# Spreading the split of the aggregation weights over 128 partitions in a fused AdaLN and FFN kernel

## The chip, the cores and the metric

One NeuronCore of a Trainium2 chip runs the whole kernel. The metric is the device time of one execution in microseconds (us), the median over runs. Before the change it is 1108.17 us, from 3 runs between 1107.98 and 1109.0.

## What is computed

The input x is 128 samples of 64 channels by 1024. Two layers follow each other, each with a residual. The change lies in the conditioning of layer 0, which is cut to this:

```python
h = gelu(cond @ W0 + b0)                 # cond is 128 x 128
h = gelu(h @ W1 + b1)
att = softmax(h @ W2 + b2)               # 128 samples x 8 experts
agg_w = einsum('bk,koi->boi', att, weight)   # one 64 x 64 matrix for each sample
agg_b = att @ bias_k
x0 = einsum('boi,bih->boh', agg_w, x) + agg_b
x = x + x0 @ (A @ B.T).T + bias          # rank 128
# layer 1: grouped convolution over 9 taps plus context,
# then x + y @ W_up.T + the LoRA of the expert with the largest gate
```

Only the eight rows of `weight` with `bias_k` beside them (8 x 4160 numbers, called wkx in the kernel) and the softmax `att` matter here.

## The kernel before, in words

The samples are worked off in 32 steps of four. Everything but the set-up is a loop over these steps (`it` in lines 1632 to 1680), and each engine has its instructions written out in a fixed order: `block.sync` (SP, nearly all DMAs), `block.gpsimd` (POOL, constants and set-up), `block.scalar` (ACT), `block.vector` (DVE) and `block.tensor` (PE). Semaphores alone tie them together, for example `d_wk` (a load has landed), `g_wk` (POOL has done a piece), `v_wk` (DVE has done a piece). No planner moves anything: an engine that waits holds up all that stands behind it.

Products are made in the type fp32r. To keep accuracy, an operand is split into a high part (a cast to fp32r) and a low part (the operand minus its high part), and three products are added: high by high, high by low, low by high. For the aggregation the three products are put into one matmul by stacking: 24 rows are 3 parts of 8 experts. `ats` (128 x 24) holds the attention's three parts side by side and is transposed to `atsT` (24 x 128); `wks` (24 x 4160) holds the three parts of the weights.

The way to this matmul before the change:

- SP loads `pack` (the conditioning's weights), then `wkr`, which is wkx three times over on 24 rows, then two pieces of x, `Br` (matrix B), `ccs`, `fsB`, `ebb`, `Ar`, the taps, the bias, `Wcr`, `Wsr` (lines 366 to 383). Line 384, `x0()`, waits for the aggregation's results to be copied out of PSUM.
- POOL makes constants, among them `low` (0 on rows 0 to 15, 1 on rows 16 to 23), and casts the first two quarters of `wkr` into `wkh` (lines 442, 443). ACT casts the other two (lines 699, 700), behind the softmax's exponential and ahead of the cast of B.
- DVE makes the softmax (lines 1134 to 1146) and then `wks` in four quarters (line 1153), each as `wkr * low - wkh`: minus the high part on rows 0 to 15 and the low part on the last 8. `ats` has minus the high part on its first 8 columns to match. Between the first and the second quarter DVE copies `atsT` out of PSUM (line 1157).
- PE runs eight matmuls of 24 x 512 (`agg_`, line 1488), two for each quarter of `wks`, then `agb_small` (line 1505) and `agb_first` (line 1509) for the bias, `bsum` (lines 1496, 1499; sums of B), `cond` (line 1517; the context) and then the first product with x, `unit_u` (line 1314).
- ACT and DVE copy the eight results to `stage` (`evac`); ACT's queue sends four samples of it to `agg` (line 653). DVE then goes on with B's low part (line 1074), and later waits for `cond` (line 1103) and for the first `v` (line 848).

The lines that hold the aggregation on PE:

```python
def agg_(c):
    pe.wait_ge(v_wk, c // 2 + 1)
    if c == 0:
        pe.wait_ge(v_mlp, 8)
    if c == 7:
        pe.wait_ge(a_ag, 1)
    pe.matmul(AGB[c][:, :], atsT[:, :], wks[:, 512 * c:512 * c + 512], start=True, stop=True).then_inc(p_ag, 1)
```

Of the kernel before, what the change touches and what calls it, by code (L numbers as in the profile page):

```python
# [5 lines left out]
C = 64  # L6
# [22 lines left out]

WO = [0, 2, 1, 3, 4, 5, 6]  # L30


def adaln_ffn(nc, xT, xP, mlp, wkx, Bd, Ad, biasP, ccT, fsX, Td, Wcd, Wsd, Ld, ebias, out):
    fp32 = mybir.dt.float32
    f32r = mybir.dt.float32r
    ALU = mybir.AluOpType
# [7 lines left out]
    with ctx:  # L44
# [3 lines left out]
        def sb(name, shape, dt=fp32):  # L48
            size = 4
            for n in shape[1:]:  # L50
                size *= n
            place[name] = place[""]
            place[""] += (size + 31) // 32 * 32
            assert place[""] <= nc.sbuf_usable_end, (name, place[""], nc.sbuf_usable_end)
            return nc.alloc_sbuf_tensor_at(name, shape, dt, offset=place[name])

        def over(name, base, shape, start=0, dt=fp32):
            return nc.alloc_sbuf_tensor_at(name, shape, dt, offset=place[base] + 4 * start)

        Wsh = sb("Wsh", [128, 7, 4, HW], f32r)  # L60
# [24 lines left out]
        wts = sb("wts", [128, E])  # L85
        low = sb("low", [128, 1])

# [17 lines left out]
        yh = sb("yh", [128, 7, 4, 128], f32r)  # L105
# [27 lines left out]
        att = small[:, 672:680]  # L133
        atn = small[:, 680:688]
# [6 lines left out]
        atsT = over("atsT", "Xh", [24, 128], 1056, f32r)  # L141
        wkr = over("wkr", "yh", [24, C * C + C])
        wks = over("wks", "yh", [24, C * C + C], 0, f32r)
# [6 lines left out]
        BW = 4 * HW  # L150
# [8 lines left out]
        y0 = over("y0", "Wsh", [128, 2, 4, 128], 6 * BW)  # L159
        wkh = over("wkh", "Wsh", [24, C * C + C], 4 * BW, f32r)  # L160
        Lr = over("Lr", "Wsl", [96, L], 5 * BW)

        def sem(name):
            return ctx.enter_context(nc.semaphore(name))

        g_con, g_wk, g_cc = (sem(n) for n in ("g_con", "g_wk", "g_cc"))
        d_mlp, d_wk, d_b, d_a, d_bi, d_cc, d_fs, d_t, d_l, d_eb = (
            sem(n) for n in ("d_mlp", "d_wk", "d_b", "d_a", "d_bi", "d_cc", "d_fs", "d_t", "d_l", "d_eb"))
        d_wc = [sem(f"d_wc{k}") for k in range(2)]
        d_w11, d_w12, d_w22, d_w21 = (sem(n) for n in ("d_w11", "d_w12", "d_w22", "d_w21"))  # L170
# [6 lines left out]
        p_u, p_tu, p_v, p_o, p_p, p_c, p_m, p_zt, p_dl = (sem(n) for n in ("p_u", "p_tu", "p_v", "p_o", "p_p", "p_c", "p_m", "p_zt", "p_dl"))  # L177
        a_mlp, a_wk, a_b, a_ag, a_a, a_t, a_l, a_wc, a_w = (sem(n) for n in ("a_mlp", "a_wk", "a_b", "a_ag", "a_a", "a_t", "a_l", "a_wc", "a_w"))
        a_txh, a_u, a_tu, a_vh, a_xr, a_xs, a_bi, a_pc, a_yh, a_cp, a_zt = (
# [6 lines left out]
        AGB = (M[0], M[1], M[2], G, H, F[0], F[1], M[0])  # L186

        def wkc(j):
            return slice(1024 * j, 1024 * j + (1024 if j < 3 else 1088))

# [70 lines left out]
        def _(sp):  # L261
# [48 lines left out]
            def load_agg1(b):  # L310
# [4 lines left out]
                             stage[4 + b:5 + b, :].rearrange("p (i o) -> p i o", i=C)).then_inc(d_gg, 16)  # L315

            def w12():
                sp.dma_start(Wsr[:, 3], Wsd[1]).then_inc(d_w12, 16)
# [50 lines left out]
            load_xT(0, 1)  # L369
            sp.dma_start(Br[:, :, :], Bd).then_inc(d_b, 16)  # L370
            sp.dma_start(ccs, ccT).then_inc(d_cc, 16)
            sp.dma_start(fsB[:, :], fsX).then_inc(d_fs, 16)
# [57 lines left out]
        @block.gpsimd  # L430
        def _(pool):
            pool.memset(ident[:, :], 0.0).then_inc(g_con, 1)
            pool.memset(low[:, :], 1.0).then_inc(g_con, 1)
            pool.wait_ge(g_con, 1)
            pool.affine_select(out=ident[:, :], in_=ident[:, :], compare_op=ALU.not_equal,
                               fill=1.0, base=0, pattern=[[-1, 128]], channel_multiplier=1).then_inc(g_con, 1)
            pool.wait_ge(g_con, 2)
            pool.affine_select(out=low[:, 0:1], in_=low[:, 0:1], compare_op=ALU.is_ge, fill=0.0, base=-16,
                               pattern=[[0, 1]], channel_multiplier=1).then_inc(g_con, 1)
            pool.memset(agg[:, :, :], 0.0).then_inc(g_con, 1)  # L440
            pool.wait_ge(d_wk, 16)
            pool.tensor_copy(wkh[:, wkc(0)], wkr[:, wkc(0)]).then_inc(g_wk, 1)
            pool.tensor_copy(wkh[:, wkc(1)], wkr[:, wkc(1)]).then_inc(g_wk, 1)
            pool.memset(onesr[:, :].bitcast(fp32), 1.0).then_inc(g_con, 1)
            for i in range(E):
                pool.memset(wts[:, i:i + 1], float(E - i)).then_inc(g_con, 1)
            pool.wait_ge(d_cc, 16)
            pool.tensor_copy(ccX[:, :, :, :], ccs.rearrange("p (g c) -> p g c", g=NG).unsqueeze(2).broadcast_to([128, NG, 8, 16])).then_inc(g_cc, 1)

        @block.scalar  # L450
        def _(act):
            def copy(dst, src):
                return act.activation(dst, src, ACT.Copy)  # L453
# [193 lines left out]
            def gg(b):  # L647

                act.wait_ge(v_ag, 2)
                act.wait_ge(a_ag, 6)  # L650
                act.wait_ge(g_con, 5)
                h, t = b % 2, b // 2
                act.dma_start(agg[64 * h:64 * h + 64, t, 64 * h:64 * h + 64],
                              stage[b:b + 1, :].rearrange("p (i o) -> p i o", i=C)).then_inc(d_gg, 16)
# [42 lines left out]
            act.activation(atn, att, ACT.Exp, bias=nmx, accum_out=ssum).then_inc(a_mlp, 1)  # L697
            act.wait_ge(d_wk, 16)
            copy(wkh[:, wkc(2)], wkr[:, wkc(2)]).then_inc(a_wk, 1)
            copy(wkh[:, wkc(3)], wkr[:, wkc(3)]).then_inc(a_wk, 1)  # L700
            act.wait_ge(d_b, 16)
# [129 lines left out]
        def _(dve):  # L831
# [298 lines left out]
            def zc0():  # L1130
                dve.wait_ge(d_eb, 16)
                zc(0)

            dve.wait_ge(p_mlp, 3)
            dve.tensor_tensor(att, F[2][:, 384:392], b2s, ALU.add).then_inc(v_mlp, 1)
# [4 lines left out]
            dve.wait_ge(v_mlp, 3)  # L1140
            dve.tensor_scalar(att, atn, rs, None, ALU.mult).then_inc(v_mlp, 1)
            dve.wait_ge(v_mlp, 4)
            dve.tensor_copy(ats[:, 16:24].bitcast(f32r), att).then_inc(v_mlp, 1)
            dve.wait_ge(v_mlp, 5)
            dve.tensor_tensor(ats[:, 8:16].bitcast(f32r), ats[:, 16:24], att, ALU.subtract).then_inc(v_mlp, 1)
            dve.tensor_scalar(ats[:, 0:8].bitcast(f32r), ats[:, 16:24], -1.0, None, ALU.mult).then_inc(v_mlp, 1)
            dve.wait_ge(g_con, 4)
            for j in range(4):
                if j < 2:
                    dve.wait_ge(g_wk, j + 1)  # L1150
                else:
                    dve.wait_ge(a_wk, j - 1)
                dve.scalar_tensor_tensor(out=wks[:, wkc(j)], in0=wkr[:, wkc(j)], scalar=low[0:24, 0:1], in1=wkh[:, wkc(j)].bitcast(fp32),
                                         op0=ALU.mult, op1=ALU.subtract).then_inc(v_wk, 1)
                if j == 0:
                    dve.wait_ge(p_mlp, 4)
                    dve.tensor_copy(atsT[:, :], M[0][0:24, 0:128]).then_inc(v_mlp, 1)

# [143 lines left out]
        def _(pe):  # L1302
# [179 lines left out]
            def agg_(c):  # L1482
                pe.wait_ge(v_wk, c // 2 + 1)
                if c == 0:
                    pe.wait_ge(v_mlp, 8)
                if c == 7:
                    pe.wait_ge(a_ag, 1)
                pe.matmul(AGB[c][:, :], atsT[:, :], wks[:, 512 * c:512 * c + 512], start=True, stop=True).then_inc(p_ag, 1)

            def bsum():  # L1490

                pe.wait_ge(a_ag, 2)
                pe.wait_ge(a_b, 1)
                pe.wait_ge(g_con, 6)
                for c in range(8):
                    pe.matmul(M[2][:, 64:66], Bh[:, c, :], onesr[:, 0:2], start=c == 0, stop=False)
                pe.wait_ge(v_b, 1)
                for c in range(8):
                    last = pe.matmul(M[2][:, 64:66], Bl[:, c, :], onesr[:, 0:2], start=False, stop=c == 7)
                last.then_inc(p_cs, 1)  # L1500
# [24 lines left out]
            pe.matmul(F[2][:, 384:392], h2, W2s, start=True, stop=True).then_inc(p_mlp, 1)  # L1525
            pe.wait_ge(g_con, 3)
            pe.wait_ge(v_mlp, 7)
            pe.transpose(M[0][0:24, 0:128], ats[:, :], ident[:, :]).then_inc(p_mlp, 1)
# [159 lines left out]
def laid_out(np, x, cond, fside, W0, b0, W1, b1, W2, b2, wk, bias_k, A, B, fbias, cw, ccw, Wup, gate, ebias, loA, loB):  # L1688
# [12 lines left out]
    wkx = np.concatenate([wk.reshape(8, C, C).transpose(0, 2, 1).reshape(8, C * C), bias_k], axis=1)  # L1701
    wkx = np.concatenate([wkx, wkx, wkx], axis=0)
    Bd = B.reshape(8, 128, RK).transpose(1, 0, 2)
# [38 lines left out]
```

## Time and profile before

| What | us |
|---|---|
| Median of 3 runs | 1108.17 |
| Lowest and highest run | 1107.98, 1109.0 |
| Span of the profiled execution, first to last instruction | 1106.9 |
| PE busy | 1080.5 (98%) |
| DVE busy | 912.0 (82%) |
| ACT busy | 605.8 (55%) |
| POOL busy | 4.6 |

The profile shows one execution. Its own time is its span of 1106.9 us and what lies around the first and the last instruction; the median of the runs stands 1.27 us over that span. PE and its weight loads (PEld) overlap, and matmuls are pipelined, so a busy PE says how little it waits and not how fast it works. "SPq" and "ACTq" are those engines' DMA issues. In a timeline row the bracket gives how long the engine had been idle and what released it.

### The profile page before, as it was taken

Reading aid. Unit: us, or ns where it says so; the run is one execution under the profiler, and the core shown is the slowest. Engines: PE = TensorE matmul, PEld = TensorE weight load, DVE = VectorE, ACT = ScalarE, POOL = GpSimd, SP = SyncE. Lnnn points to the kernel's source line nnn. Section 1 sums busy time; section 2 is a strip of 40 time slices with the busy share of each in tenths; the row PEclk is TensorE's granted clock in tenths of the full one; section 3 lists DMA queues with packets and bytes.
Section 4 is the critical chain, followed back from the end, with each engine's and each line's share of the span. In section 5 each row is a group of like instructions: output and inputs, shape, how many; then the busy total and the mean of one; then the engine's idle time right before and its main releaser. Section 6 shows DMA issues by size and latency. Waiting matters only on the chain.

```text
span 1106.9 us, 19141 instructions
## 1 busy us (share of the span) xinstructions
PE 1080.5 (98%) x7020; PEld 1049.8 (95%) x7020; DVE 912.0 (82%) x1670; ACT 605.8 (55%) x1243; POOL 4.6 (0%) x17
## 2 busy tenths in 40 slices
PE   6699999999999999999999999999999999999998
PEld 4589999999999999999999999999999999999998
DVE  6999888878888888887887887887887887888774
ACT  5765555655565555565554565554565555555441
POOL 1000000000000000000000000000000000000000
PEclk9799999999999999999999999999999999999999
DMA  9755444455444545445455444546444545543421
GB/s 342 221 133 151 136 113 122 148 155 143 136 115 112 147 152 150 134 115 121 136 150 158 128 112 123 139 145 160 130 117 114 142 142 161 133 125 92 107 58 77
DMA packets 118481, 152.03 MB, mean 137 GB/s; under 512 B 21885, under 2 KB 92285, under 8 KB 118237
## 3 DMA queue, kind: packets, MB, share of 16 engines
q1 hardware_dynamic: 116660, 148.36, 48.7%
q10 hardware_dynamic: 1728, 2.46, 0.7%
q8 instruction: 56, 0.92, 0.3%
q14 instruction: 37, 0.30, 0.1%
HBM read 80.87 MB, written 35.95 MB: 106 GB/s over the span
## 4 chain that ended last, share of the span: by engine, by line
PE 91%; DVE 4%; DMA 1%; ACT 1%; issue 1%; SPq 1%; ACTq 0%; DVEq 0%
PE M L1445 40%; PE H L1445 9%; PE G L1445 9%; PE F L1394 8%; PE F L1344 8%; PE F L1315 3%; PE F L1316 2%; PE F L1314 2%; PE M L1379 2%; PE G L1379 2%; PE M L1480 2%; SPq L355 1%; DMA Xr<-x 1%; PE F L1331 1%; PE F L1332 1%
## 5 line engine op out<-in xcount | busy, mean ns | idle before, releaser
L1445 PE MATMUL M<-Wsh,yh 128*128 128x384 f32 x896 | 308.3, 344 | 0.8 <-DVE yl L976 0.8
L1445 PE MATMUL M<-Wsl,yh 128*128 128x384 f32 x896 | 302.6, 338 | 0.0
L1445 PE MATMUL M<-Wsh,yl 128*128 128x384 f32 x896 | 302.3, 337 | 0.0
L925 DVE STREAM_TRANSPOSE yr<-F 128x512 f32<-128x512 f32 x126 | 90.2, 716 | 110.7 <-PE F L1394 110.7
L1445 PEld LDWEIGHTS M<-Wsh,yh 128*128 128x128 f32 x896 | 168.5, 188 | 4.4 <-DVE yl L976 1.1
L1445 PEld LDWEIGHTS M<-Wsl,yh 128*128 128x128 f32 x896 | 168.8, 188 | 2.7
L1445 PEld LDWEIGHTS M<-Wsh,yl 128*128 128x128 f32 x896 | 168.2, 188 | 0.0
L453 ACT ACTIVATE yh<-yr 128x1024 fp32r<-128x1024 f32 (+1 forms) x127 | 120.3, 948 | 20.1 <-DVE yr L940 14.9
L554 ACT ACTIVATE F<-G,cbX 128x128 f32<-128x128 f32 x252 | 70.4, 342 | 81.7 <-PE G L1379 81.7
L554 ACT ACTIVATE F<-M,cbX 128x128 f32<-128x128 f32 x260 | 72.6, 342 | 63.4 <-PE M L1379 63.4
L453 ACT ACTIVATE F<-biasb 128x512 f32<-128x512 f32 x124 | 74.5, 601 | 43.4 <-DVE yr L925 42.7
L868 DVE TENSOR_TENSOR x<-F,x 128x512 f32<-128x512 f32 x124 | 82.5, 685 | 0.7
L453 ACT ACTIVATE zst<-M 96x128 fp32r<-96x128 f32 x32 | 8.8, 276 | 132.9 <-PE M L1462 132.9
L836 DVE TENSOR_TENSOR xTl<-xTr,xTh 128x1024 fp32r<-128x1024 f32 x64 | 78.0, 1218 | 0.0
L1445 PE MATMUL G<-Wch,yh 128*128 128x292 f32 x256 | 76.5, 299 | 0.7 <-DVE yl L959 0.6
L1394 PE MATMUL F<-Xh,Th 128*128 128x256 f32 x256 | 75.2, 294 | 1.7 <-DVE Xl L910 1.0
L1445 PE MATMUL G<-Wcl,yh 128*128 128x292 f32 x256 | 76.2, 297 | 0.0
L1445 PE MATMUL H<-Wcl,yh 128*128 128x292 f32 x256 | 76.1, 297 | 0.0
L1445 PE MATMUL G<-Wch,yl 128*128 128x292 f32 x256 | 76.0, 297 | 0.0
L1445 PE MATMUL H<-Wch,yh 128*128 128x292 f32 x256 | 76.0, 297 | 0.0
L1445 PE MATMUL H<-Wch,yl 128*128 128x292 f32 x256 | 76.0, 297 | 0.0
L902 DVE TENSOR_TENSOR Xl<-Xd,Xh 128x1024 fp32r<-128x1024 f32 x62 | 75.5, 1218 | 0.0
(199 smaller groups left out, 2529.9 us busy)
## 6 DMA issues: line engine op xcount, KB each, us to landing
x<-in_xP_dram SPq DMA_DIRECT2D x64, 516.0 KB, 4.2
xTr<-in_xT_dram SPq DMA_DIRECT2D x64, 512.0 KB, 3.8
Xr<-x SPq DMA_DIRECT2D x506, 64.5 KB, 2.5
out_dram<-x SPq DMA_DIRECT2D x62, 516.0 KB, 3.4
agb<-agb_scratch SPq DMA_DIRECT2D x31, 128.0 KB, 3.4
agg<-agg_scratch SPq DMA_DIRECT2D x60, 32.0 KB, 3.3
Wsr<-in_Wsd_dram SPq DMA_DIRECT2D x2, 768.0 KB, 11.4
Wsr<-in_Wsd_dram ACTq DMA_DIRECT2D x2, 768.0 KB, 7.5
```

The lines of the kernel that those rows point to most:

```text
L453: return act.activation(dst, src, ACT.Copy)
L554: last = act.activation(F[g % 2][:, 128 * b:128 * b + 128].rearrange("p (e i) -> p e i", e=2), pbank(s, g)[:, 64 * b:64 * b + 64].unsqueez ...
L836: dve.tensor_tensor(xl(s, h)[:, :, :], xsrc(s, h)[:, :, :], xh(s, h)[:, :, :].bitcast(fp32), ALU.subtract).then_inc(v_txl, 1)
L868: dve.tensor_tensor(dst, obank(s, i)[:, :].rearrange("p (c a) -> p c a", c=4), dst, ALU.add).then_inc(v_x1, 1)
L902: dve.tensor_tensor(l_[:, 0:2], d_[:, 0:2], h_[:, 0:2].bitcast(fp32), ALU.subtract).then_inc(v_xs, 1)
L925: dve.transpose(dst.rearrange("p j k m -> p (j k) m").rearrange("p (k r) (g b n) -> p g b k r n", r=2, g=2, b=4)[:, g % 2], F[g % 2][:, :] ...
L1314: pe.matmul(F[2][:, 0:256], Bh[:, 4 * h + c, :], xh(s, h)[:, c, :], start=first, stop=False)
L1315: pe.matmul(F[2][:, 0:256], Bh[:, 4 * h + c, :], xl(s, h)[:, c, :], start=False, stop=False)
L1344: last = pe.matmul(obank(s, i)[:, :], w[:, q].rearrange("p g b n -> p (g b n)"), m[:, 4 * h:4 * h + 4, :].rearrange("p c a -> p (c a)"), s ...
L1379: last = pe.matmul(pbank(s, g)[:, 0:256], w[:, g, 2, :], m[:, 2, b0:b0 + 4, :].rearrange("p b i -> p (b i)"), start=n_ == 0, stop=n_ == 2)
L1394: last = pe.matmul(dst[:, e], w[:, g, e, :], m[:, e, b0:b0 + 4, :], start=False, stop=n_ == 2, skip_group_check=True)
L1445: last = pe.matmul(dst, w[:, y, k, :], m, start=fresh and n_ == 0, stop=k == 3 and n_ == 2, skip_group_check=True)
```

## The change

`wkx` is no longer stacked three times but laid out as 128 rows of 260 numbers: row 16k + j holds columns 260j to 260j + 259 of expert k. So 16 neighbouring partitions hold one expert. POOL casts all of it in one instruction and DVE subtracts in one instruction, on 128 partitions. Three DMAs from SP then put the parts onto the 24 rows of `wks`: the high part on rows 0 to 7 and 8 to 15, the low part on rows 16 to 23. Since the signs are now all positive, the attention needs no negative copy: one broadcast copy writes its first and third part. The matmuls wait for all three DMAs (48 on `d_wks`). `low` and its two constants go, POOL's other constants move ahead of its wait for the load, and ACT's two casts go. Cut of declarations and of the renumbered waits, the diff is:

```diff
-        wkr = over("wkr", "yh", [24, C * C + C])
-        wkh = over("wkh", "Wsh", [24, C * C + C], 4 * BW, f32r)
+        wkr = over("wkr", "Wsh", [128, KW], 4 * BW)
+        wkh = over("wkh", "Wsh", [128, KW], 4 * BW + 320, f32r)
+        wkl = over("wkl", "Wsh", [128, KW], 4 * BW + 640, f32r)
...
+            def wk_rows(t, part, made):
+
+                sp.wait_ge(made, 1)
+                sp.dma_start(wks[8 * t:8 * t + 8, :].bitcast(fp32).rearrange("k (j n) -> k j n", j=16), part[:, :].bitcast(fp32)).then_inc(d_wks, 16)
...
             sp.dma_start(Br[:, :, :], Bd).then_inc(d_b, 16)
+            wk_rows(0, wkh, g_wk)
+            wk_rows(1, wkh, g_wk)
+            wk_rows(2, wkl, v_wk)
             sp.dma_start(ccs, ccT).then_inc(d_cc, 16)
...
             pool.memset(ident[:, :], 0.0).then_inc(g_con, 1)
-            pool.memset(low[:, :], 1.0).then_inc(g_con, 1)
...
-            pool.wait_ge(g_con, 2)
-            pool.affine_select(out=low[:, 0:1], in_=low[:, 0:1], compare_op=ALU.is_ge, fill=0.0, base=-16,
-                               pattern=[[0, 1]], channel_multiplier=1).then_inc(g_con, 1)
             pool.memset(agg[:, :, :], 0.0).then_inc(g_con, 1)
-            pool.wait_ge(d_wk, 16)
-            pool.tensor_copy(wkh[:, wkc(0)], wkr[:, wkc(0)]).then_inc(g_wk, 1)
-            pool.tensor_copy(wkh[:, wkc(1)], wkr[:, wkc(1)]).then_inc(g_wk, 1)
             pool.memset(onesr[:, :].bitcast(fp32), 1.0).then_inc(g_con, 1)
             for i in range(E):
                 pool.memset(wts[:, i:i + 1], float(E - i)).then_inc(g_con, 1)
+            pool.wait_ge(d_wk, 16)
+            pool.tensor_copy(wkh[:, :], wkr[:, :]).then_inc(g_wk, 1)
...
-            act.wait_ge(d_wk, 16)
-            copy(wkh[:, wkc(2)], wkr[:, wkc(2)]).then_inc(a_wk, 1)
-            copy(wkh[:, wkc(3)], wkr[:, wkc(3)]).then_inc(a_wk, 1)
             act.wait_ge(d_b, 16)
...
+            dve.wait_ge(g_wk, 1)
+            dve.tensor_tensor(wkl[:, :], wkr[:, :], wkh[:, :].bitcast(fp32), ALU.subtract).then_inc(v_wk, 1)
             dve.wait_ge(p_mlp, 3)
...
-            dve.tensor_scalar(att, atn, rs, None, ALU.mult).then_inc(v_mlp, 1)
+            dve.tensor_tensor(att, atn, rs.broadcast_to([128, 8]), ALU.mult).then_inc(v_mlp, 1)
             dve.wait_ge(v_mlp, 4)
-            dve.tensor_copy(ats[:, 16:24].bitcast(f32r), att).then_inc(v_mlp, 1)
+            at3 = ats[:, :].rearrange("p (t k) -> p t k", t=3)
+            dve.tensor_copy(at3[:, 0::2, :].bitcast(f32r), att.unsqueeze(1).broadcast_to([128, 2, 8])).then_inc(v_mlp, 1)
             dve.wait_ge(v_mlp, 5)
-            dve.tensor_tensor(ats[:, 8:16].bitcast(f32r), ats[:, 16:24], att, ALU.subtract).then_inc(v_mlp, 1)
-            dve.tensor_scalar(ats[:, 0:8].bitcast(f32r), ats[:, 16:24], -1.0, None, ALU.mult).then_inc(v_mlp, 1)
-            dve.wait_ge(g_con, 4)
-            for j in range(4):
-                if j < 2:
-                    dve.wait_ge(g_wk, j + 1)
-                else:
-                    dve.wait_ge(a_wk, j - 1)
-                dve.scalar_tensor_tensor(out=wks[:, wkc(j)], in0=wkr[:, wkc(j)], scalar=low[0:24, 0:1], in1=wkh[:, wkc(j)].bitcast(fp32),
-                                         op0=ALU.mult, op1=ALU.subtract).then_inc(v_wk, 1)
-                if j == 0:
-                    dve.wait_ge(p_mlp, 4)
-                    dve.tensor_copy(atsT[:, :], M[0][0:24, 0:128]).then_inc(v_mlp, 1)
+            dve.tensor_tensor(at3[:, 1, :].bitcast(f32r), att, at3[:, 0, :], ALU.subtract).then_inc(v_mlp, 1)
+            dve.wait_ge(p_mlp, 4)
+            dve.tensor_copy(atsT[:, :], M[0][0:24, 0:128]).then_inc(v_mlp, 1)
...
             def agg_(c):
-                pe.wait_ge(v_wk, c // 2 + 1)
                 if c == 0:
-                    pe.wait_ge(v_mlp, 8)
+                    pe.wait_ge(d_wks, 48)
+                    pe.wait_ge(v_mlp, 7)
...
     wkx = np.concatenate([wk.reshape(8, C, C).transpose(0, 2, 1).reshape(8, C * C), bias_k], axis=1)
-    wkx = np.concatenate([wkx, wkx, wkx], axis=0)
+    wkx = wkx.reshape(128, KW)
```

## Rows read from the trace of the kernel before

**Rows 1.** The page: PE busy and granted clock in 40 slices, tenths.
```profile
PE   6699999999999999999999999999999999999998
...
PEclk9799999999999999999999999999999999999999
```

**Rows 2.** Stretch 100 to 1000 us: length, PE, PEld, DVE, ACT, POOL busy, clock, DMA share, GB/s.
```profile
100.00:1000.00 900.00, 899.94 (x5939) 882.16 (x5938) 747.50 (x1393) 494.67 (x1035) 0.00 (x0) 1.00 0.50 136
```

**Rows 3.** The chain that ended last, first 70 us: start, us, what.
```profile
8.95 1.17 DVE wks L1153
...
10.33 4.01 DVE wks L1153 x3
14.38 0.79 PE F L1488
15.17 0.43 PE M L1488
...
20.36 1.92 PE G L1517 x8
```

**Rows 4.** Timeline of the aggregation: start, us, engine, line, idle before and its releaser.
```profile
7.69 0.77 DVE L1141 TENSOR_SCALAR small<-small 128x8 f32<-128x8 f32 x1
...
8.50 0.17 DVE L1143 CAST ats<-small 128x8 fp32r<-128x8 f32 x1
...
9.10 0.37 PE L1528 MATMUL M<-ident,ats 128*24 128x128 f32 x1 [2.70 <-DVE ats L1146]
...
10.06 0.27 DVE L1157 CAST atsT<-M 24x128 fp32r<-24x128 f32 x1
...
10.44 0.50 PEld L1488 LDWEIGHTS M<-wks,atsT 24*128 24x128 f32 x2 [1.28 <-DVE wks L1153]
...
15.58 0.28 PEld L1505 LDWEIGHTS G<-wks,atsT 24*128 24x128 f32 x1 [0.70 <-DVE stage L1055]
```

**Rows 5.** Timeline, where DVE and ACT wait for PE before 29 us.
```profile
22.39 0.61 DVE L1103 TENSOR_SCALAR cbX<-G,fsB 128x128 f32<-128x128 f32 x2 [1.10 <-PE G L1517]
...
25.82 0.38 ACT L453 ACTIVATE u<-F 128x256 f32<-128x256 f32 x1 [3.94 <-PE F L1316]
...
28.32 0.48 DVE L848 SCALAR_TENSOR_TENSOR v<-agb,csB,F 128x256 f32<-128x256 f32 x1 [1.17 <-PE F L1332]
```

**Rows 6.** Timeline, first instructions behind the loads, with two POOL copies.
```profile
3.29 0.80 PE L1521 MATMUL F<-small 128*128 128x128 f32 x2 [3.29 <-DMA small<-in_mlp_dram]
...
6.14 1.03 POOL L442 CAST wkh<-wkr 24x1024 fp32r<-24x1024 f32 x1 [4.23 <-DMA wkr<-in_wkx_dram]
...
10.62 1.06 ACT L453 ACTIVATE Bh<-Br 128x1024 fp32r<-128x1024 f32 x1 [1.22 <-DMA Br<-in_Bd_dram]
10.84 1.16 POOL L448 COPY ccX<-small 128x512 f32<-128x512 f32 x1 [2.40 <-DMA small<-in_ccT_dram]
```

**Rows 7.** Stretches, columns as in rows 2.
```profile
4.00:6.00 2.00, 1.08 (x4) 0.70 (x4) 0.00 (x0) 0.97 (x3) 0.00 (x0) 1.00 0.63 131
...
8.00:10.00 2.00, 0.37 (x1) 0.09 (x1) 1.93 (x5) 1.40 (x2) 0.43 (x6) 1.00 1.07 393
...
30.00:32.00 2.00, 1.42 (x3) 1.16 (x4) 2.00 (x3) 2.00 (x3) 0.00 (x0) 0.61 0.94 337
...
42.00:44.00 2.00, 0.00 (x0) 0.00 (x0) 2.00 (x4) 2.00 (x3) 0.00 (x0) 0.50 0.74 108
```

**Rows 8.** DMA issues to 60 us: tensors, queue, count, KB each, us to landing.
```profile
Xr<-x SPq DMA_DIRECT2D x20, 64.5 KB, 2.5
...
Br<-in_Bd_dram SPq DMA_DIRECT2D x1, 512.0 KB, 8.0
...
wkr<-in_wkx_dram SPq DMA_DIRECT2D x1, 390.0 KB
```

**Rows 9.** Timeline: an SP issue and a DVE row of 128x256.
```profile
3.08 0.80 SPq L371 DMA_DIRECT2D small<-in_ccT_dram  x1
...
30.11 0.42 DVE L855 TENSOR_TENSOR vl<-v,vh 128x256 fp32r<-128x256 f32 x1
```

More of the change, by code:

```diff
@@ L30 @@
 WO = [0, 2, 1, 3, 4, 5, 6]
+KW = 260
 def adaln_ffn(nc, xT, xP, mlp, wkx, Bd, Ad, biasP, ccT, fsX, Td, Wcd, Wsd, Ld, ebias, out):
@@ L85, in adaln_ffn @@
         wts = sb("wts", [128, E])
-        low = sb("low", [128, 1])
         xTh = sb("xTh", [128, 4, 256], f32r)
@@ L168, in adaln_ffn @@
             sem(n) for n in ("d_mlp", "d_wk", "d_b", "d_a", "d_bi", "d_cc", "d_fs", "d_t", "d_l", "d_eb"))
+        d_wks = sem("d_wks")
         d_wc = [sem(f"d_wc{k}") for k in range(2)]
@@ L177, in adaln_ffn @@
         p_u, p_tu, p_v, p_o, p_p, p_c, p_m, p_zt, p_dl = (sem(n) for n in ("p_u", "p_tu", "p_v", "p_o", "p_p", "p_c", "p_m", "p_zt", "p_dl"))
-        a_mlp, a_wk, a_b, a_ag, a_a, a_t, a_l, a_wc, a_w = (sem(n) for n in ("a_mlp", "a_wk", "a_b", "a_ag", "a_a", "a_t", "a_l", "a_wc", "a_w"))
+        a_mlp, a_b, a_ag, a_a, a_t, a_l, a_wc, a_w = (sem(n) for n in ("a_mlp", "a_b", "a_ag", "a_a", "a_t", "a_l", "a_wc", "a_w"))
         a_txh, a_u, a_tu, a_vh, a_xr, a_xs, a_bi, a_pc, a_yh, a_cp, a_zt = (
@@ L186, in adaln_ffn @@
         AGB = (M[0], M[1], M[2], G, H, F[0], F[1], M[0])
-        def wkc(j):
-            return slice(1024 * j, 1024 * j + (1024 if j < 3 else 1088))
         def bankA(s):
@@ L650, in gg @@
                 act.wait_ge(a_ag, 6)
-                act.wait_ge(g_con, 5)
+                act.wait_ge(g_con, 3)
                 h, t = b % 2, b // 2
@@ L1493, in bsum @@
                 pe.wait_ge(a_b, 1)
-                pe.wait_ge(g_con, 6)
+                pe.wait_ge(g_con, 4)
                 for c in range(8):
@@ L1525, in _ @@
             pe.matmul(F[2][:, 384:392], h2, W2s, start=True, stop=True).then_inc(p_mlp, 1)
-            pe.wait_ge(g_con, 3)
-            pe.wait_ge(v_mlp, 7)
+            pe.wait_ge(g_con, 2)
+            pe.wait_ge(v_mlp, 6)
             pe.transpose(M[0][0:24, 0:128], ats[:, :], ident[:, :]).then_inc(p_mlp, 1)
```

## The prediction

> **What bounds the kernel now.** I read the page first: in its 40 slices PE is at 9 tenths everywhere but in the first two, with 6 tenths each and a granted clock of 9 and 7 tenths [rows 1]. The stretches say the same: from 100 to 1000 us PE is busy 899.94 of 900 us and DVE 747.50 [rows 2]. The change touches nothing in there, so it can only move the moment at which that stretch begins. About 0.2% (2.2 us) is what a measurement of this kernel can tell from no change.
>
> The second view is the chain that ended last, in its first 26 us [rows 3]. It runs through DVE's four operations on wks (line 1153): 1.17 us and, after the copy of atsT, 4.01 us for the other three. From there it goes to the aggregation matmuls on PE, which follow each other every 0.43 us at the end, then through the sums of B and the context matmuls. The timeline shows the same as waits: the first aggregation weight load starts at 10.44, after 1.28 us of waiting for wks, and the eighth matmul is over when line 1505 starts at 15.58 [rows 4]. So eight matmuls that need 8 x 0.43 = 3.4 us took 5.1 us, since DVE doled out wks in four pieces.
>
> Then I asked whether a shift there reaches the end. Behind it DVE waits 1.10 us for the context matmuls (line 1103) and 1.17 us for the first v, and ACT waits 3.94 us for the first u [rows 5]. PE is thus the last to arrive up to 28 us, and a shift of the aggregation moves everything behind it by as much, as long as no load takes its place.
>
> **The change, part by part.**
>
> *DVE's four operations go*: 1.17 + 4.01 = 5.2 us off DVE [rows 3]. In their place DVE has one subtraction of 128x260, at 0.42 us by the 128x256 row [rows 9]. POOL has one cast of 260 columns, by its 1024 columns in 1.03 us and its 512 in 1.16 us between 0.26 and 0.59 us [rows 6]. ACT loses two casts. I cost the cast and the subtraction at nothing: DVE has nothing to do before the logits, and both end before SP's queue has room for their result (below). Should wkr land late, they would cost their own 0.7 to 1.0 us.
>
> *The softmax chain* loses two operations, and line 1141 becomes a tensor product: 0.77 us against 0.17 us for its neighbours of 128x8 [rows 4]. That is 0.6 + 2 x 0.1 = 0.8 us off the way to atsT, which before ended at 10.33. Its PE transpose ended at 9.47 and its copy takes 0.27 us, but the copy also stood behind the first wks operation. Without both, atsT is ready at 9.47 - 0.8 + 0.1 + 0.27 = about 9.0. This is worth something only if wks is there by then.
>
> *The load of wkr* shrinks from 390 KB on 24 rows to 130 KB (133,120 bytes) on 128. Before, the first matmul found its load at 3.29 and POOL found wkr at 6.14, 2.85 us for 390 KB, while the stretch from 4 to 6 us moved 131 GB/s at a DMA share of 0.63, and that from 8 to 10 us 393 GB/s at 1.07 [rows 6, 7]. On 128 rows I take 393 GB/s, so 0.34 us, and wkr at 3.6. The two pieces of x and B follow in the same queue and need, as before, 10.62 - 6.14 = 4.48 us [rows 6]; B lands at 8.1 in place of 10.62.
>
> *SP waits.* SP now waits for POOL's cast (about 4.0) and for DVE's subtraction (about 4.6) ahead of the load of ccT, which it issued at 3.08 [rows 9]. Behind it stand ccT, fsX, ebias, A, the taps, the bias, both halves of Wc, two quarters of Ws and x. At 0.4 to 0.8 us an issue, ccT goes out at about 6 and not at 3.08. That alone costs nothing: the queue has work till 8.1, and loads take longer to move than to issue. POOL's copy of ccT is needed by the context matmuls alone (before at 20.36, [rows 3]).
>
> *The three DMAs* are the price. They stand behind B, so they begin at about 8.1. Each carries 133,120 bytes onto 8 rows. From below: by bytes at 393 GB/s 0.34 us each, 1.0 us in all. From above: the only row with so few destination rows is the old wkr load, 16,640 bytes on each of 24 rows in 2.85 us, and each new DMA puts just as many bytes on each of its rows, so 3 x 2.85 = 8.55 us one after the other, or 2.85 us if the three run side by side [rows 6, 8]. The small DMAs of 64.5 KB (2.5 us to landing) tell of the time around a DMA, and here that lies beside B's data [rows 8]. I take the price by row, nearer to one after the other, since they share a queue: 7.3 us, that is 2.45 us each, an estimate that leaves 0.4 us of each landing to overlap with the next as ccT's did with B's (0.22 us apart, [rows 6]).
>
> The row alone doesn't tell whether the bytes or the few rows made the old load slow. The Trainium skill (SBUF — State Buffer, "Door 1: The DMA port swizzle") says it is the rows: a transfer's rate goes by the ports that its partitions reach, and four neighbouring partitions share one, measured at 27.6 GB/s. By that page the old load would run at 6 x 27.2 = 163 GB/s, 2.45 us, and the trace's 2.85 us agrees better with this than with the 1.0 us of its bytes; a new DMA, on two ports, would take 2.45 us as well, while a rule of bytes would make the sum come out faster than before.
>
> *The sum.* wks complete at 8.1 + 7.3 = 15.4, first matmul 15.5, eighth done at 15.5 + 3.44 = 18.95 where it was 15.58: +3.4 us. DVE's two stage copies and B's low part shift by less, since DVE is no longer late itself. 1108.17 + 3.4 = **1111.5 us**. The profiled span of 1106.9 us would become 1110.3; the span is 1.27 us under the median of the runs shown, which I take as what lies around it.
>
> **The rivals.**
>
> *A. The DMAs run at the rate of their bytes* (the other side). Place: the queue behind B. Price 1.0 us: wks at 9.1, the matmuls at 9.2, done at 12.65: -2.9 us, 1105.3. With the three side by side at half that rate, -1.9 us. For it: their packets come from SBUF and not from memory. Against: the 2.85 us of the old load. It decides if a DMA takes under 0.9 us: then the matmuls end 1.3 us or more earlier. The Trainium skill (DMA: Bandwidth & Descriptors, "Why a DMA increments its semaphore by 16 and not by 1") would put such a DMA on 8 of the 16 DMA engines, as 8 is the largest number up to 16 that divides both 128 and 8; no row here shows it, and by it rival A would give -1.9 us.
>
> *B. Few rows cost what they did, but the three overlap*: 8.1 + 2.85 = 10.95, matmuls done at 14.5: -1.1 us, 1107.1. For it: they write different rows. Against: one queue.
>
> *C. The loads behind become the bound.* The old load's 2.5 us beyond its bytes go, 7.3 us come: what stands behind B in the queue lands 8.1 + 7.3 - 10.62 = 4.8 us later, while the compute moves by 3.4. If a load with less than 1.4 us in hand is on the way (a quarter of Ws, x), the shift is 4.8 us: 1113.0. Against: ACT's 3.94 us and DVE's waits for PE [rows 5] say that loads were not last before 28 us.
>
> *D. The softmax part is hidden.* This is part of the forecast: atsT at 9.0 waits 6.4 us for wks. Only under A does it pay.
>
> PE's granted clock falls after its pauses, to 0.61 at 30 to 32 us and 0.50 at 42 to 44 us [rows 7]. The pauses stay as they are; a dip that begins earlier or later I count at 0.5 us either way, an estimate from the 1.42 us of PE work at 0.61, which would be 0.5 us shorter at the full clock [rows 7].
>
> **How the numbers follow.** Forecast (one after the other) 0.52, with its own range from 5.7 us for the three (+1.8, 1109.9) to 8.55 us (+4.6, 1112.8). A 0.18, of which 0.08 is below -2.2 us. B 0.18. C 0.12. Faster 0.08; same 0.18 + 0.10 and 0.02 of the forecast's low end = 0.30; slower 0.50 + 0.12 = 0.62. The range reaches from 1106.3, which leaves out the fastest part of A, to 1113.2, which takes in C.
>
> **What the profile will show.** Right: the first aggregation load at about 15.5, with a wait for DMA ahead of it of some 6 us after atsT; the eight matmuls every 0.43 us without a pause; B found by ACT at about 8; line 1505 at about 19. Wrong: aggregation starting before 12; or wks there at 15.5 and DVE still late. If PE reaches line 1505 later by 3.4 us and the end does not move, the shift was absorbed between 28 and 100 us, which I hold for unlikely as DVE and PE there wait for one another.

## The result and the profile after

| | before | after |
|---|---|---|
| Median | 1108.37 us (6 runs, 1107.98 to 1109.0) | 1112.31 us (6 runs, 1110.12 to 1113.14) |
| Ratio, 95% interval | | 1.003 [1.002, 1.004] |
| Profiled execution: span | 1106.9 us | 1110.1 us (the run itself 1111.94) |

The change makes the kernel slower by 3.9 us in the medians and by 3.2 us between the two profiled spans. 3.4 us were forecast.

The page after, PE's busy time and granted clock in 40 slices, against [rows 1]:

```profile
PE   5699999999999999999999999999999999999998
...
PEclk9799999999999999999999999999999999999999
```

Stretches after, with the columns of [rows 2]:

```profile
4.00:6.00 2.00, 1.08 (x4) 0.70 (x4) 0.43 (x1) 0.96 (x3) 0.02 (x1) 1.00 0.96 315
...
8.00:10.00 2.00, 0.37 (x1) 0.10 (x1) 0.51 (x3) 0.00 (x0) 0.00 (x0) 1.00 0.94 181
10.00:12.00 2.00, 0.00 (x0) 0.00 (x0) 0.00 (x0) 0.00 (x0) 0.00 (x0) 1.00 0.96 189
12.00:14.00 2.00, 0.00 (x0) 0.00 (x0) 0.00 (x0) 1.93 (x3) 0.00 (x0) 1.00 1.10 220
...
100.00:1000.00 900.00, 899.90 (x5943) 881.67 (x5942) 748.54 (x1396) 496.32 (x1036) 0.00 (x0) 1.00 0.50 136
```

Only the first slice of PE differs, and the long middle is as it was [rows 2]. From 8 to 14 us the DMA engines are as busy as before (shares 0.94 to 1.10, against 1.07 in [rows 7]) and move half as much: 181 to 220 GB/s where 8 to 10 us had 393.

The packets that start after, first from 4 to 8 us, then from 8 to 10 us:

```profile
DMA packets 337, 1.19 MB, mean 298 GB/s; under 512 B 47, under 2 KB 47, under 8 KB 337
...
DMA packets 287, 0.36 MB, mean 181 GB/s; under 512 B 128, under 2 KB 225, under 8 KB 287
```

A packet of the three DMAs is one piece of 260 numbers, 1,040 bytes; one of x or B is 4,096 bytes. No packet between 512 bytes and 2 KB starts from 4 to 8 us, and 97 (225 - 128) start from 8 to 10, beside 62 bigger ones (287 - 225). So the three begin at 8 us, while the last of x and B still run: in the trace the first of their 384 packets starts at 8.07 and the last at 14.43.

The timeline after, from the load of wkr to the first v. Each row has its start, duration, engine and line, and in brackets how long the engine had been idle and for what:

```profile
3.62 0.40 POOL L449 CAST wkh<-wkr 128x260 fp32r<-128x260 f32 x1 [1.62 <-DMA wkr<-in_wkx_dram]
4.05 1.52 SPq L320 DMA_DIRECT2D wks<-wkh  x2
4.06 0.43 DVE L1135 TENSOR_TENSOR wkl<-wkr,wkh 128x260 fp32r<-128x260 f32 x1 [4.06 <-POOL wkh L449]
...
5.61 0.60 SPq L320 DMA_DIRECT2D wks<-wkl  x1
...
8.82 0.28 DVE L1150 CAST atsT<-M 24x128 fp32r<-24x128 f32 x1 [0.56 <-PE M L1521]
...
12.07 1.06 ACT L456 ACTIVATE Bh<-Br 128x1024 fp32r<-128x1024 f32 x1 [4.61 <-DMA Br<-in_Bd_dram]
...
16.11 0.92 PEld L1481 LDWEIGHTS M<-wks,atsT 24*128 24x128 f32 x3 [7.64 <-DMA wks<-wkl]
16.12 1.64 PE L1481 MATMUL M<-wks,atsT 24*128 24x512 f32 x3 [7.34 <-DMA wks<-wkl]
...
19.69 0.25 PE L1498 MATMUL G<-wks,atsT 24*128 24x64 f32 x1
...
21.54 1.18 ACT L456 ACTIVATE Wch<-Wcr 128x1168 fp32r<-128x1168 f32 x1 [0.82 <-DMA Wcr<-in_Wcd_dram]
...
29.90 0.38 ACT L456 ACTIVATE u<-F 128x256 f32<-128x256 f32 x1 [2.96 <-PE F L1309]
...
32.40 0.48 DVE L848 SCALAR_TENSOR_TENSOR v<-agb,csB,F 128x256 f32<-128x256 f32 x1 [1.30 <-PE F L1325]
...
35.31 1.76 DVE L1113 TENSOR_TENSOR Wsr<-Wsr 128x1536 f32<-128x1536 f32 x1 [0.70 <-DMA Wsr<-in_Wsd_dram]
```

What took DVE 5.2 us is done in 0.83 us, by 4.5. Then PE waits 7.34 us for the three DMAs. The weight load of the first aggregation matmul starts at 16.11, where it was 10.44 [rows 4]. The matmuls no longer pause, so the bias matmul behind them (line 1498, before 1505) is 4.1 us later (19.69 against 15.58), and u and v are 4.1 us later as well [rows 5].

The chain that ended last, after, in its first 55 us (start, duration, what):

```profile
10.08 11.43 DMA Wcr<-in_Wcd_dram
24.85 10.37 DMA Wsr<-in_Wsd_dram
```

These two loads stand where the chain before had DVE's wks operations [rows 3]. That is the second thing the change did: the loads behind the three DMAs land later too. ACT waits 0.82 us for Wcr and DVE 0.70 us for Ws. SP also issues them later, since it waits for POOL and has three more DMAs to issue; before, Wcr was issued at 7.76:

```profile
7.76 1.02 SPq L378 DMA_DIRECT2D Wcr<-in_Wcd_dram  x2
```

Kernel 4 below bears on whether the late issue or the three DMAs held it.

### The profile page after: what moved, and what is told of

Its sections match the earlier page's. It is cut to its first block, busy times and chain, and to the rows that moved or that the text cites. A ratio compares the mean times of both kernels' runs of the same rounds, so it can differ in the third digit from the quotient of the medians.

```text
span 1110.1 us, 19132 instructions
## 1 busy us (share of the span) xinstructions
PE 1078.3 (97%) x7020; PEld 1049.3 (95%) x7020; DVE 906.1 (82%) x1666; ACT 603.7 (54%) x1241; POOL 2.3 (0%) x14
## 4 chain that ended last, share of the span: by engine, by line
PE 89%; DVE 4%; DMA 3%; SPq 1%; issue 1%; ACT 1%; ACTq 0%; DVEq 0%; POOL 0%
PE M L1438 40%; PE H L1438 9%; PE G L1438 9%; PE F L1387 8%; PE F L1337 7%; PE F L1307 2%; PE F L1309 2%; PE F L1308 2%; PE M L1372 2%; PE G L1372 2%; PE M L1473 2%; DMA Wcr<-in_Wcd_dram 1%; DMA Wsr<-in_Wsd_dram 1%; SPq L360 1%; DMA Xr<-x 1%
## 5 line engine op out<-in xcount | busy, mean ns | idle before, releaser
L456 ACT ACTIVATE yh<-yr 128x1024 fp32r<-128x1024 f32 (+1 forms) x127 | 120.4, 948 | 19.6 <-DVE yr L940 14.5
```

## The experiments

The question was which property of the three DMAs costs the time: their few neighbouring rows, their place in the queue, their number, or the bytes. The table gives four points of each profiled execution in us. "Weight load" is the start of the first aggregation weight load, "bias" the start of the bias matmul, "Wsl" the start of DVE's second `Wsl` subtraction (line 1070 in the kernel before), and "span" the profiled span. The last column is the measured time over the median of before on the same chip (one run, except for after, spread and spread ahead). The row of "Wsl" in the kernel before:

```profile
56.45 1.75 DVE L1070 TENSOR_TENSOR Wsl<-Wsr,Wsh 128x1536 fp32r<-128x1536 f32 x1
```

| kernel | weight load | bias | Wsl | span | time over before |
|---|---|---|---|---|---|
| before | 10.44 | 15.58 | 56.45 | 1106.9 | |
| after | 16.11 | 19.69 | 60.61 | 1110.1 | +3.9 |
| 1 three loads | 13.44 | 18.57 | 59.70 | 1109.9 | +3.3 |
| 2 two parts | 13.96 | 17.55 | 58.94 | 1109.2 | +2.7 |
| 3 ACT's queue | 29.20 | 32.77 | 73.42 | 1123.3 | +16.8 |
| 4 spread | 12.99 | 16.57 | 57.81 | 1107.5 | +0.8 |
| 5 softmax alone | 10.23 | 15.37 | 57.26 | 1108.2 | +1.5 |
| 6 spread, ahead | 9.90 | 13.48 | 60.95 | 1110.8 | +4.1 |
| 7 neighbours, ahead | 13.15 | 21.14 | 62.10 | 1111.7 | +5.1 |
| 8 spread, ACT's queue | 25.80 | 29.38 | 70.91 | 1120.5 | +13.9 |

### 1. The kernel before with its load in three DMAs of 8 rows

```diff
-            sp.dma_start(wkr[:, :], wkx).then_inc(d_wk, 16)
+            for t in range(3):
+                sp.dma_start(wkr[8 * t:8 * t + 8, :], wkx[8 * t:8 * t + 8, :]).then_inc(d_wk, 16)
...
-            pool.wait_ge(d_wk, 16)
+            pool.wait_ge(d_wk, 48)
```

> The kernel before with one edit: wkr, the same 24 rows from memory, is loaded by three DMAs of 8 rows each. Theory P (a DMA is priced by how few rows it writes, about 2.4 us for 16,640 bytes on each of 8 rows, one after another in the queue): wkr lands at 3.3 + 7.3 = 10.6 us and not at 6.14, so POOL's first cast starts 4.5 us later, and the time rises by 3 to 4 us. Rival Q (the rows cost nothing; what cost in the changed kernel was the place behind x and B): 390 KB land as before, POOL's first cast at 6 to 6.5 us, and the time stays.

Timeline of this kernel, POOL's first cast:

```profile
10.04 1.03 POOL L443 CAST wkh<-wkr 24x1024 fp32r<-24x1024 f32 x1 [8.12 <-DMA wkr<-in_wkx_dram]
```

The same bytes, onto the same rows, from the same memory, land 3.9 us later (10.04 against 6.14 in [rows 6]) when 8 rows go at a time: 2.85 + 3.9 = 6.75 us for the three, 2.25 us each. So the bytes do not set the time of such a load, and the price by rows holds without the new code. Rival A keeps only its other reason, that the new DMAs read from SBUF; kernel 2 takes that away.

### 2. After, without the third DMA

```diff
             wk_rows(1, wkh, g_wk)
-            wk_rows(2, wkl, v_wk)
...
-                    pe.wait_ge(d_wks, 48)
+                    pe.wait_ge(d_wks, 32)
...
-                pe.matmul(AGB[c][:, :], atsT[:, :], wks[:, 512 * c:512 * c + 512], start=True, stop=True).then_inc(p_ag, 1)
+                pe.matmul(AGB[c][:, :], atsT[0:16, :], wks[0:16, 512 * c:512 * c + 512], start=True, stop=True).then_inc(p_ag, 1)
```

> The changed kernel without its third DMA; this leaves the product of high attention and low weights out of the aggregation (16 rows and not 24). Theory P: the first aggregation matmul starts one DMA's price earlier, 16.1 - 2.4 = 13.7 us. Rival Q (position in the queue; the three together take 1 to 2 us): it starts 0.3 to 0.7 us earlier, at about 15.6 us.

Timeline of this kernel, first aggregation matmul:

```profile
13.97 1.64 PE L1480 MATMUL M<-wks,atsT 16*128 16x512 f32 x3 [5.20 <-DMA wks<-wkh]
```

One DMA less saves 16.12 - 13.97 = 2.15 us. So the three go one after the other, which is against rival B, and one of them costs 2.15 us from SBUF as well, where 2.45 was estimated and rival A needed less than 0.9.

### 3. After, with the three DMAs issued by ACT

```diff
-            wk_rows(0, wkh, g_wk)
-            wk_rows(1, wkh, g_wk)
-            wk_rows(2, wkl, v_wk)
             sp.dma_start(ccs, ccT).then_inc(d_cc, 16)
...
             act.activation(atn, att, ACT.Exp, bias=nmx, accum_out=ssum).then_inc(a_mlp, 1)
+            wk_rows(0, wkh, g_wk)
+            wk_rows(1, wkh, g_wk)
+            wk_rows(2, wkl, v_wk)
```

> The changed kernel with the three DMAs issued by ACT, behind the softmax's exponential at about 7.5 us, and not by SP; ACT's queue is empty then, and SP waits for nothing. Theory P: three times 2.4 us from about 8.6 us, first aggregation matmul at 15.5 to 16.5 us as in the changed kernel. Rival Q: without x and B ahead of them they land within 2 to 3 us, first matmul at 10 to 11.5 us.

Timeline of this kernel:

```profile
6.88 1.24 ACTq L686 DMA_DIRECT2D wks<-wkh  x1
...
8.85 0.73 ACTq L686 DMA_DIRECT2D wks<-wkl  x1
10.43 1.06 ACT L448 ACTIVATE Bh<-Br 128x1024 fp32r<-128x1024 f32 x1 [2.94 <-DMA Br<-in_Bd_dram]
...
29.20 1.64 PE L1481 MATMUL M<-wks,atsT 24*128 24x512 f32 x3 [20.38 <-DMA wks<-wkl]
```

Neither theory had this. A queue of their own, issued by 9.6 us, brought the DMAs home at 29.2, 20 us after the last issue, while SP's big loads went on beside them. B came at 10.43, so even without the three behind it in the queue it did not land by 8.1. The packets of both queues from 14 to 22 us (q1 is SP's, q10 ACT's; packets, MB, share of the engines' time):

```profile
q1 hardware_dynamic: 524, 2.33, 93.5%
q10 hardware_dynamic: 226, 0.22, 10.3%
```

ACT's queue moved 226 packets in 8 us beside SP's 524 bigger ones; at that pace the 384 packets of the three need 13.6 us. The Trainium skill (DMA: Bandwidth & Descriptors, "Queues, rings and completion order") says that an engine alternates between its queues packet by packet, where a packet can hold several of the pieces that the trace counts. The trace agrees so far that both queues moved from 14 to 22 us; which engine a packet ran on it does not tell, so the turns are not shown.

### 4. After, with the 24 rows four partitions apart

The rows of `wks` lie on partitions 0, 4, ... 28, then 64, 68, ... 92, then 32, 36, ... 60. POOL and DVE first fill the 96 rows with zeros, and the attention's columns are laid out alike.

```diff
...
+                r0 = (0, 64, 32)[t]
                 sp.wait_ge(made, 1)
-                sp.dma_start(wks[8 * t:8 * t + 8, :].bitcast(fp32).rearrange("k (j n) -> k j n", j=16), part[:, :].bitcast(fp32)).then_inc(d_wks, 16)
+                sp.dma_start(wks[r0:r0 + 32:4, :].bitcast(fp32).rearrange("k (j n) -> k j n", j=16), part[:, :].bitcast(fp32)).then_inc(d_wks, 16)
```

> The changed kernel with the 24 rows spread over 96 partitions, 4 apart (rows 0 to 28, 64 to 92 and 32 to 60), the rows between filled with zeros by POOL and DVE in their idle time; the same three DMAs with the same packets, the same matmuls over 96 rows. Theory P, in the form that neighbouring rows share a way into SBUF and rows 4 apart don't: a DMA takes 0.6 to 0.8 us, the first aggregation matmul starts at 10.5 to 11.5 us, B is found by ACT before 10.6 us, and the time is 1106 to 1108.5 us. Rival D (the price is one of the DMA itself, 8 rows to 8 engines in pieces of 1,040 bytes, wherever the rows are): first matmul at 15.5 to 16.5 us, time 1111 to 1113 us.

Timeline of this kernel:

```profile
4.06 1.51 SPq L325 DMA_DIRECT2D wks<-wkh  x2
5.62 0.60 SPq L325 DMA_DIRECT2D wks<-wkl  x1
...
9.91 1.14 SPq L391 DMA_DIRECT2D Wcr<-in_Wcd_dram  x2
10.21 1.06 ACT L463 ACTIVATE Bh<-Br 128x1024 fp32r<-128x1024 f32 x1 [2.81 <-DMA Br<-in_Bd_dram]
...
12.99 1.65 PE L1490 MATMUL M<-wks,atsT 96*128 96x512 f32 x3 [4.20 <-DMA wks<-wkl]
...
18.59 1.18 ACT L463 ACTIVATE Wch<-Wcr 128x1168 fp32r<-128x1168 f32 x1 [1.00 <-DMA Wcr<-in_Wcd_dram]
```

Issued at the same moments, with the same bytes and the same number of rows, the three are there 3.1 us sooner (12.99 against 16.12), and B 1.9 us sooner. Wcr, issued at 9.91 here and at 10.08 in the kernel after, is found at 18.59 and not at 21.54, so these 3.0 us do not come from the late issue. The time is 1109.13 us (10 runs, 1108.42 to 1110.34) against 1108.33 (13 runs), ratio 1.0005 [0.9995, 1.0015]: the loss of the change is gone within what can be measured. The expected first matmul was missed by 1.5 us, so rows close together are only part of the cost.

### 5. The kernel before with line 1141 as a tensor product

```diff
-            dve.tensor_scalar(att, atn, rs, None, ALU.mult).then_inc(v_mlp, 1)
+            dve.tensor_tensor(att, atn, rs.broadcast_to([128, 8]), ALU.mult).then_inc(v_mlp, 1)
```

> The kernel before with one edit of the softmax chain alone: line 1141 as a tensor product. If DVE's chain into wks hangs on the softmax, line 1141 takes 0.17 and not 0.77 us, the first weight load of the aggregation starts at 9.8 in place of 10.44 us, the bias matmul (15.58 before) at 15.0 us, and the time falls by about 0.6 us (too little for one run to show). Rival: DVE then waits for POOL's second cast (over at 8.15 us) or ACT's second (9.4 us), and the bias matmul moves by under 0.3 us.

Timeline of this kernel:

```profile
7.11 1.03 POOL L443 CAST wkh<-wkr 24x1024 fp32r<-24x1024 f32 x1
...
10.23 0.50 PEld L1488 LDWEIGHTS M<-wks,atsT 24*128 24x128 f32 x2 [1.28 <-DVE wks L1153]
...
15.37 0.28 PEld L1505 LDWEIGHTS G<-wks,atsT 24*128 24x128 f32 x1 [0.70 <-DVE stage L1055]
```

And the operation itself, in the same timeline:

```profile
7.76 0.41 DVE L1141 TENSOR_TENSOR small<-small 128x8 f32<-128x8 f32 x1
```

It gains 0.2 us on the aggregation and not 0.6: beside POOL's cast the tensor product takes 0.41 us. In the kernel after, where POOL is idle then, it takes 0.17. The shift of 0.2 is the rival's (under 0.3), but not for its reason: DVE goes from line 1146 to line 1153 without waiting for a cast. The single time, +1.5 us, is not a verdict, since the nine runs of before beside it spread over 1.6 us (1107.69 to 1109.32).

### 6. Spread rows, the three DMAs ahead of x and B

This is kernel 4 with the three DMAs moved in SP's queue, and with ACT's copies of the aggregation moved ahead of its cast of B, so that they don't wait for B.

```diff
             sp.dma_start(wkr[:, :], wkx).then_inc(d_wk, 16)
-            load_xT(0, 0)
-            load_xT(0, 1)
-            sp.dma_start(Br[:, :, :], Bd).then_inc(d_b, 16)
             wk_rows(0, wkh, g_wk)
             wk_rows(1, wkh, g_wk)
             wk_rows(2, wkl, v_wk)
+            load_xT(0, 0)
+            load_xT(0, 1)
+            sp.dma_start(Br[:, :, :], Bd).then_inc(d_b, 16)
...
-            act.wait_ge(d_b, 16)
-            copy(Bh[:, :, :], Br[:, :, :]).then_inc(a_b, 1)
-            txh(0, 0)
-            txh(0, 1)
-
             evac(0)
...
             evac(7)
+
+            act.wait_ge(d_b, 16)
+            copy(Bh[:, :, :], Br[:, :, :]).then_inc(a_b, 1)
+            txh(0, 0)
+            txh(0, 1)
```

> The spread rows (4 apart), with the three DMAs ahead of x and B in SP's queue, and ACT copying the aggregation's results out before it casts B and x. Theory P with the start-up shift passed on: wks at 8 us, first aggregation matmul with atsT at 9.0 to 9.8 us, bias matmul at 13 us (15.58 before), the first u about 2 us earlier than before, time 1105.5 to 1107.5 us. Rival C (the loads behind, which now come about 1.5 us later than before, become the bound): the first u no more than 1 us earlier, time 1108 to 1110 us.

Timeline of this kernel:

```profile
9.90 1.65 PE L1490 MATMUL M<-wks,atsT 96*128 96x512 f32 x3 [1.04 <-DMA wks<-wkl]
...
13.48 0.26 PE L1507 MATMUL G<-wks,atsT 96*128 96x64 f32 x1
...
21.12 1.18 ACT L463 ACTIVATE Wch<-Wcr 128x1168 fp32r<-128x1168 f32 x1 [3.79 <-DMA Wcr<-in_Wcd_dram]
...
35.04 1.76 DVE L1120 TENSOR_TENSOR Wsr<-Wsr 128x1536 f32<-128x1536 f32 x1 [2.40 <-DMA Wsr<-in_Wsd_dram]
```

The aggregation is done 2.1 us earlier than before the change, and the kernel is slower: 1112.58 us (5 runs, 1111.88 to 1113.71) against 1108.46, ratio 1.0039 [1.0025, 1.0053]. Everything behind the three now arrives late: ACT waits 3.79 us for Wcr and DVE 2.40 us for Ws. Rival C is real; here it takes all of the gain and 4 us more.

Two stretches of this kernel and, last, one of kernel 4, with the columns of [rows 2]:

```profile
4.00:6.00 2.00, 1.09 (x4) 0.68 (x4) 0.43 (x1) 0.95 (x3) 0.02 (x1) 1.00 0.11 18
...
28.00:30.00 2.00, 0.80 (x4) 0.83 (x4) 1.73 (x3) 0.84 (x2) 0.00 (x0) 0.50 1.05 409
...
4.00:6.00 2.00, 1.09 (x5) 0.76 (x4) 0.42 (x1) 1.02 (x3) 0.00 (x0) 1.00 0.95 342
```

So the three DMAs' own time is not all of the delay. SP must wait for POOL's cast with x and B still behind it and issues nothing from 1.6 to 4.1 us, and the DMA engines stand nearly idle from 4 to 6 us (0.11, against 0.95 in kernel 4). PE's granted clock is also at 0.50, the lower of its two levels (1.2 of 2.4 GHz), from 28 to 36 us, after PE was busy for only 0.44 of the 2 us from 26 to 28; in kernel 4 it is 1.00 until 32. What each is worth was not separated.

### 7. Neighbouring rows, the three DMAs ahead of x and B

The first half of the diff of kernel 6, made on the kernel after.

> The changed kernel (24 neighbouring rows) with one edit: the three DMAs stand ahead of x and B in SP's queue. Theory P with 2.1 us a DMA as the loads of 8 rows showed: begin at about 5.3, first aggregation matmul at 11.8 to 12.4 us; B is found by ACT only at 15 to 16 us. Theory M (some 3 us of the changed kernel's wait came from mixing with x and B on the same DMA engines): the same 12 us. Rival D (8 engines in 1,040-byte pieces are slow by themselves, from SBUF to SBUF): first matmul at 14 us or later.

Timeline of this kernel:

```profile
13.15 1.64 PE L1481 MATMUL M<-wks,atsT 24*128 24x512 f32 x3 [4.36 <-DMA wks<-wkl]
...
17.07 1.06 ACT L456 ACTIVATE Bh<-Br 128x1024 fp32r<-128x1024 f32 x1 [9.60 <-DMA Br<-in_Bd_dram]
...
20.55 0.79 PE L1481 MATMUL M<-wks,atsT 24*128 24x512 f32 x1 [4.05 <-ACT stage L456]
```

With only wkr ahead of them, the three still need until 13.15, some 9 us from their first issue at 4.06; as in kernel 6 the DMA engines are nearly idle from 4 to 6 us (share 0.12). That lies between what was expected, 12 us and 14. They are 3.0 us sooner than in the kernel after, and B is 5.0 us later. The eighth matmul then waits 4.05 us for a copy that ACT makes behind the cast of B.

### 8. Spread rows, the three DMAs issued by ACT

The diff of kernel 3, made on kernel 4.

> The three DMAs from ACT's queue as in the run that reached the first aggregation matmul at 29.2 us, but with the rows 4 apart. Theory R (the two queues take turns on each DMA engine, so that every piece of the three waits for a turn behind SP's loads): first matmul still at 22 to 29 us. Rival P (few neighbouring rows held it up): 11 to 14 us.

Timeline of this kernel:

```profile
8.93 0.83 ACTq L693 DMA_DIRECT2D wks<-wkl  x1
...
10.03 1.06 ACT L451 ACTIVATE Bh<-Br 128x1024 fp32r<-128x1024 f32 x1 [2.53 <-DMA Br<-in_Bd_dram]
...
25.80 1.65 PE L1490 MATMUL M<-wks,atsT 96*128 96x512 f32 x3 [16.91 <-DMA wks<-wkl]
```

Spread rows are 3.4 us sooner here than neighbouring ones, and still home only 16 us after their last issue. So it is the second queue beside a full one that costs most here, and not the rows, as theory R had it.

### The runs side by side

Six of the kernels make a table of two causes: the place of the three DMAs, and the spacing of their rows. The entries are the start of the first aggregation matmul.

| place of the three DMAs | neighbouring rows | four apart | difference |
|---|---|---|---|
| ahead of x and B | 13.15 | 9.90 | 3.25 |
| behind x and B (the change) | 16.12 | 12.99 | 3.13 |
| on ACT's queue | 29.20 | 25.80 | 3.40 |

Within 0.3 us the two causes simply add. The spacing is worth 3.1 to 3.4 us for three DMAs, 1.0 to 1.1 us each, wherever they stand. Standing behind x and B instead of ahead costs 3.0 to 3.1 us more. The Trainium skill (SBUF — State Buffer, "Door 1: The DMA port swizzle") would have the spacing worth more: by it eight neighbouring rows reach 2 ports and rows four apart 8, which at its 27.2 GB/s a port is an estimate of 2.45 and 0.61 us, so 1.8 us for each DMA. The direction agrees; of the size the runs show 1.0 to 1.1.

## Why the prediction was right

**The start passes to the end.** This held. In the table of all kernels, the shift of DVE's operation at 56.45 us agrees with the shift of the span within 1 us, in every row from 0.8 to 17 us: after 4.2 and 3.2, spread 1.4 and 0.6, kernel 8 14.5 and 13.6. The bias matmul's shift agrees with the span's within 1 us too, in all but kernels 5 and 6. In kernel 5 it is 0.2 us earlier and the span 1.3 us longer, a difference that a single profile leaves open. In kernel 6 it is 2.1 us earlier, but at 57 us the shift is 4.5 us later, since the loads had taken over by then. So the time goes by whichever comes last to the steady stretch, compute or loads.

**The cast and the subtraction cost nothing.** Right for wks: wkr was found at 3.62 (3.6 forecast), the cast took 0.40 us, the subtraction 0.43, and both were done long before the first packet of the three at 8.07. SP's waits make it issue the loads behind later, Wcr at 10.08 and not at 7.76; kernel 4 has the same late issues and is within 0.8 us of the kernel before, so they cost little if anything.

**B lands at 8.1, and the three begin behind it.** Half of this held. The three began at 8.07, but B was found only at 12.07, 1.45 us later than before [rows 6] and not 2.5 us earlier. The step gave x and B the 4.48 us that lay between wkr and B before, and had a queue finish one DMA ahead of the next. Neither is so. The 4.48 us were not their whole time: before the change, x moved beside wkr already, 64 packets of more than 2 KB (76 - 12, none of them wkr's) from 4 to 6 us, and wkr was found only at 6.14.

```profile
DMA packets 76, 0.26 MB, mean 131 GB/s; under 512 B 12, under 2 KB 12, under 8 KB 76
```

B also came only at 10.0 to 10.4 in kernels 3 and 8, where the three were not in its queue. And the three slow what they follow: with the same issues B was found at 10.21 when spread rows follow it and at 12.07 when neighbouring ones do. What holds B's last part back in kernels 3 and 8 stays open.

**The three take 7.3 us, one after the other.** The price by rows was the right choice, and serial was right: kernels 1, 2, 4 and 7 all speak against bytes alone, and kernel 2 gives 2.15 us for one, 6.45 us for three. From their first packet to the first matmul, 8.07 to 16.12, they took 8.05 us, 0.75 more than was put. The sum counted the time around a DMA at nothing, as if it lay beside B's data; but 1.7 us pass between their last packet at 14.43 and the matmul. Of the 6.45 us, 3.1 to 3.4 are the neighbouring rows (1.0 to 1.1 for each). What the other half is made of was not tried.

**wks at 15.4, the first matmul at 15.5.** Measured 16.12: the beginning held and the price was 0.7 us short. That the beginning held is luck in part. The sum took it from B's landing, and the three began 4 us before B was found.

**Eight matmuls without a pause, +3.4 us.** Right in kind: they follow each other every 0.43 us, from 16.12 to 19.69. The shift was 4.1 us at line 1498, 0.7 us more than forecast, and 3.2 us in the profiled span and 3.9 us in the medians. In the chain the steady stretch's matmuls start 4.15 us later at first (107.12 against 102.97) and 3.3 us later near the end (1089.14 against 1085.82), so the profiled execution made up the rest in the stretch that the change does not touch.

**Softmax.** atsT was ready at 9.10 (9.0 forecast) and then waited 7 us, so rival D is right and this part gave nothing. Its reason was half wrong: in kernel 5 the tensor product takes 0.41 us where the operation before took 0.77, and 0.2 us of that reach the aggregation. The step from 0.41 to 0.17 comes only in the kernel after. That POOL's idleness makes it is likely but not shown: in kernel 5 the reciprocal just before took 0.16 us beside the same cast.

**Rivals.** A (rate of the bytes) and B (the three overlap) fell to kernels 1 and 2. C (the loads become the bound) came true in part: in the kernel after the waits are 0.70 and 0.82 us and the first part of the chain runs through Wcr and Ws, but the end moved by 3.2 to 3.9 us and not by 4.8. **The clock**: the dips to 0.50 only moved along; the stretch from 42 to 44 us of [rows 7] has its like at 46 to 48 in the kernel after.

```profile
46.00:48.00 2.00, 0.00 (x0) 0.00 (x0) 2.00 (x3) 2.00 (x3) 0.00 (x0) 0.50 0.72 116
```

No kernel beat the one before; the nearest is the spread one, the same within its interval.

## What to carry to other kernels

A DMA onto a handful of rows holds the DMA engines for a time that its bytes don't show, and holds up its neighbours in the queue; before moving work from an engine into such DMAs, compare with the slowest few-row load of the trace and not with the stretch of the best rate. If few rows can't be avoided, spread them over partitions, but look at what stands behind them as well: putting them first got them home earlier and made later loads the bound, also because the queue then waited for a cast with nothing issued. An idle engine's queue was no way around a full one here.

## What the runs showed of the hardware that was not expected

- Three DMAs of 130 KB on ACT's queue, beside SP's full one, were home 16 to 20 us after their last issue (kernels 3 and 8). Behind x and B in SP's queue they were home 10 us after it (kernel after, 6.2 to 16.1).
- A DMA behind a load in the same queue was on the engines before that load had landed, and slowed it: the three began at 8.07, and B was found at 12.07 with the three behind it on neighbouring rows, at 10.21 with them spread.
- A DVE product of 128x8 took 0.41 us beside a POOL cast (kernel 5) and 0.17 us with POOL idle (kernel after).
